# A graph network on one core: order of the work at the start of the node stage and at the end of the attention stage

### What does this kernel compute?

```python
def sage_mean(h, src, dst, W_self, W_neigh, b):
    agg = segment_sum(h[src], dst)
    deg = segment_sum(ones, dst)
    return h @ W_self + (agg / maximum(deg, 1)) @ W_neigh + b

x = layernorm(x + sage_mean(relu(sage_mean(x, ...)), ...))
# attention block
q, k, v, e = x @ Wq + bq, x @ Wk + bk, x @ Wv + bv, edge_attr @ We + be
attn = softmax over the edges of one dst of (q[dst] * (k[src] + e)).sum(-1) / sqrt(128)
out = segment_sum((v[src] + e) * attn, dst) + x @ Wskip + bskip
lin = (layernorm(out) * ln_g + ln_b) @ Wlin + blin
y = elu(lin + x)
x = layernorm(x + y)
```

### What was edited?

In the node phase four things move.

- The split counts (lines 487 to 491, eight small matmuls) go from pass 1 to pass 0, ahead of the wait for ScalarE's `k`.
- VectorE no longer waits for the transposed rows (line 641) in the setup: the two copies are put at the end of its pass 1 (`rows_dve`), so that the first statistics of block 0 stand ahead of them; TensorE still waits for the copies at the end of its pass 1.
- GpSimd does 20 redirections ahead of the passes, before the load of `dst_row`, where it did 12, and then two moves in each of passes 0 to 7, where it did three.
- Behind the passes, the wait for all stores to land at step 0 is divided: half of the queues at step 4, the others at step 8.

In attention's drain, ScalarE's last step (`finished`, line 1707) of a tile goes from the end of a turn to the next turn, behind `turned`, `exponential` and `squared`; VectorE's `final_sum` goes behind the comparison `d_same` (line 1927).

```diff
@@ weights_pe (TensorE)
                 pe.matmul(pb[4][:], C_s[:], Wv_s[:]).then_inc(s_sp, 1)
-                a("k")
-            if it == 1:
                 w("split")
                 for c, at in ((0, 1), (1, 0)):
                     pe.matmul(pb[5][:, 3 * P + c:3 * P + c + 1], split_T[:, at:at + P], fwd[:, P - 1:P], start=True, stop=False)
                     t = pe.matmul(pb[5][:, 3 * P + c:3 * P + c + 1], split_H[:, at:at + P], bwd[:, 0:1], start=False, stop=True)
                 t.then_inc(s_sp, 1)
+                a("k")
+            if it == 1:
                 for h in range(H):
@@ setup_dve (VectorE)
             d("deg", v.reciprocal(rows_f[:, 4, :], deg))
-            p("rows")
+
+        def rows_dve(v):
+
+            v.wait_ge(s_sp, pm["rows"])
             v.tensor_copy(look[:, 1, :], pb[5][:, 0:TILES])
-            d("rows", v.tensor_copy(rdeg[:], pb[5][:, P:P + TILES]))
+            v.tensor_copy(rdeg[:], pb[5][:, P:P + TILES]).then_inc(s_sv, 1)
@@ b_dve, end of a pass
+                if isinstance(it, int) and it == 1:
+                    rows_dve(v)
@@ b_pool (GpSimd)
-        FIRST = 12
+        FIRST = 20
+        SHORT = 8
...
-                for m in range(FIRST + 3 * it, min(FIRST + 3 * it + 3, B_MOVES)):
+                begin = FIRST + 3 * it - min(it, SHORT)
+                for m in range(begin, min(begin + (2 if it < SHORT else 3), B_MOVES)):
                     move(m)
@@ a_dve
-                    if s == 0:
-                        stored(v)
+                    if s == 4:
+                        kept(v, dma_st1, X1_LAG)
+                    if s == 8:
+                        done(v, "b_o")
+                        kept(v, dma_st, OUT_LAG)
@@ d_act (ScalarE)
                 if live(c) and a >= NT:
                     squared(c)
+                if live(d - 1) and a > NT:
+                    finished(d - 1)
...
-
-                if live(d) and a >= NT:
-                    finished(d)
@@ d_dve (VectorE)
-                if live(d) and a >= NT:
-                    final_sum(d)
-
                 if live(b):
                     v.tensor_scalar(d_same[b % 2], dst_row[:, b * P:(b + 1) * P], dst_f[:, b + 1:b + 2], None,
                                     ALU.is_equal).then_inc(step("d_same"), 1)
+
+                if live(d) and a >= NT:
+                    final_sum(d)
```

More of the change, by code:

```diff
@@ L1085, in done, with kept @@
             eng.wait_ge(step(name), CREDIT + B_LAG[name] + b_passes(name))
-        def stored(eng):
-            done(eng, "b_o")
+        def kept(eng, queues, lag):
             for k in range(4):
-                eng.wait_ge(dma_st[k], landed(len(range(k, NBLK + OUT_LAG, 4))))
-                eng.wait_ge(dma_st1[k], landed(len(range(k, NBLK + X1_LAG, 4))))
+                eng.wait_ge(queues[k], landed(len(range(k, NBLK + lag, 4))))
         def a_dve(v):
```

### What does the profiler show before the change?

One profiled execution on the slowest core, in us unless ns is written; L12 is line 12 of the kernel. 1 busy time (PEld: TensorE's weight loads), 2 busy tenths in 40 slices (PEclk: granted clock), 3 DMA queues, 4 the chain that ended last, 5 costly groups with the idle time before them and its releaser, 6 DMA issues. The chain is left out here.

```text
span 1587.8 us, 34839 instructions
## 1 busy us (share of the span) xinstructions
PE 1459.5 (92%) x8665; PEld 1112.5 (70%) x8665; DVE 1295.8 (82%) x6053; ACT 1137.9 (72%) x3197; POOL 1016.8 (64%) x1026
## 2 busy tenths in 40 slices
PE   5899999999999996999599968999999999999984
PEld 4677777777777774888466634777777777777764
DVE  3799999999999997666378845888888888888873
ACT  2699999999999996444267742777777777777763
POOL 5788888888878884776267726466566665665421
PEclk9999999999999997999799989999999999999996
DMA  3856566665544432333179953233333333333210
GB/s 90 179 142 154 150 160 154 149 159 160 167 139 134 138 133 80 92 94 85 51 253 289 287 181 94 85 91 90 85 91 92 91 87 88 91 91 85 67 44 8
DMA packets 144983, 194.61 MB, mean 123 GB/s; under 512 B 27887, under 2 KB 69406, under 8 KB 144854
## 3 DMA queue, kind: packets, MB, share of 16 engines
q1 hardware_dynamic: 117098, 155.29, 31.3%
q0 software_dynamic: 26336, 36.26, 11.3%
q10 hardware_dynamic: 1420, 1.60, 0.3%
HBM read 105.09 MB, written 96.92 MB: 127 GB/s over the span
## 5 line engine op out<-in xcount | busy, mean ns | idle before, releaser
L1466 POOL DMA_INDIRECT big<-x_tab,look x196 | 200.0, 1021 | 92.1 <-issue 58.1
L1483 POOL DMA_INDIRECT out_dram<-big,idx x98 | 100.7, 1027 | 209.2 <-PE pb L1563 69.9
L776 PEld LDWEIGHTS pb<-MG_s,big 128*128 128x128 f32 x784 | 141.6, 190 | 123.6 <-ACT big L818 107.7
L776 PE MATMUL pb<-MG_s,big 128*128 128x256 f32 x784 | 196.3, 393 | 28.5 <-ACT big L818 28.5
L792 ACT ACTIVATE big<-big 128x128 f32<-128x128 f32 x392 | 169.4, 482 | 1.6 <-DVE big L919 1.6
L756 PE MATMUL pb<-Ws1c_s,big 128*128 128x128 f32 x784 | 152.3, 276 | 0.0
L755 PE MATMUL pb<-C_s,big 128*128 128x128 f32 x784 | 152.2, 276 | 0.0
L1802 DVE CUSTOM_DVE_ANT_0 big<-pb,big,zero 128x128 f32<-128x128 f32 x392 | 119.4, 344 | 38.1 <-PE pb L1608 37.7
L1210 POOL DMA_INDIRECT big<-h1e_tab,hidx x98 | 98.0, 999 | 71.0 <-issue 34.1
L946 POOL TENSOR_TENSOR big<-big,cl 128x512 f32<-128x512 f32 x98 | 124.8, 1273 | 27.7 <-DVE big L909 27.6
L1539 PEld LDWEIGHTS pb<-big 128*128 128x128 f32 x792 | 104.0, 192 | 53.9 <-issue 36.6
(11 more groups left out here) (359 smaller groups left out, 4110.6 us busy)
## 6 DMA issues: line engine op xcount, KB each, us to landing
big<-in_x_dram SPq DMA_DIRECT2D x98, 256.0 KB
x_tab<-big SPq DMA_DIRECT2D x98, 256.0 KB
out_dram<-big SPq DMA_DIRECT2D x98, 256.0 KB, 2.2
c_ve<-ve_tab SPq DMA_DIRECT2D x98, 256.0 KB, 2.7
ve_tab<-c_ve SPq DMA_DIRECT2D x66, 256.0 KB
h1e_tab<-a_rows SPq DMA_DIRECT2D x25, 256.0 KB, 2.6
x_tab<-a_rows SPq DMA_DIRECT2D x25, 256.0 KB
big<-in_edge_attr_dram SPq DMA_DIRECT2D x97, 64.0 KB, 1.8
```

The lines of the kernel that those rows point to most:

```text
L776: t = pe.matmul(o, b_x1T[:, r * P:(r + 1) * P], MG_s[:], start=True, stop=True)
L1466: g.indirect_dma_start(out=o, out_offset=None, in_=x1_tab, in_offset=bass.IndirectOffsetOnAxis(ap=look[:, a, j:j + 1], axis=0), bounds_che ...
```

### What were the times without the change?

| what | before |
|---|---|
| time, median of 3 (lowest to highest) | 1589.57 us (1588.47 to 1590.0) |
| profiled execution: its time, its span | 1589.63 us, 1587.8 us |
| busy: TensorE, VectorE, ScalarE, GpSimd | 1459.5, 1295.8, 1137.9, 1016.8 us |
| 40 to 50 us: TensorE, VectorE, ScalarE, GpSimd busy | 7.75, 3.14, 4.69, 3.28 of 10 us |
| 200 to 300 us: the same | 95.92, 98.12, 94.67, 81.22 of 100 us |
| 1500 to 1550 us: the same | 41.29, 37.72, 34.15, 13.61 of 50 us |
| GpSimd's additions (line 946) of passes 2 to 9 start at | 54.05, 59.19, 64.60, 70.08, 75.22, 80.63, 86.10, 91.65 us |
| VectorE's step b_z (line 909) of passes 3 to 9 starts at | 55.71, 61.74, 68.55, 77.79, 84.58, 90.38, 96.13 us |
| attention's products (line 1539) in the drain start at | 1507.86, 1513.42, 1518.67, 1523.90, 1529.48, 1534.79, 1539.96, 1546.58, 1553.33, 1558.29 us |

### What happened to the run time?

The kernel needs nearly the same time, 0.29% less.

The changed kernel takes 1583.62 us (median of 20 executions, 1580.90 to 1586.79) where the kernel before takes 1588.68 us (20 executions, 1585.49 to 1591.15). The ratio is 0.9971, with a 95% interval of 0.9964 to 0.9978, so 3.5 to 5.7 us are gained.

The account below looks back on a forecast made before the run. It took VectorE to bound the node phase and a chain round TensorE, VectorE and ScalarE the drain. From 1589.6 us, 2 for the fill and 3.5 for the drain came off: 1584.1 us, range 1580.5 to 1587.5.

Parts of the forecast that it names:

- GpSimd sets the end of the fill: Node phase's first passes: GpSimd, not earlier statistics, sets the end; first addition about 1.5 us later, near 55.6 us.
- Additions get out of VectorE's way: Node phase's first passes: GpSimd's pass takes 4.0 us instead of 5.4, sparing 3 to 4 of 6.2 us lost.
- the steady place: Node phase's first passes: GpSimd's additions come right behind VectorE's b_z, reached some two passes sooner.
- The net of the fill: Node phase's first passes: later first addition set against fewer hold-ups of VectorE, a gain of about 2 us.
- What the earlier statistics would be worth without the redirections: Node phase's start: counts in pass 0 and earlier statistics bring block 0's first norm some 4 us forward, without setting the end.
- Drain turns of 5.0 us and 3.5 us of gain: Attention's drain: turns of about 5.35 us become about 5.0 over ten turns, gaining 3.5 us.
- the way to the other side: Fill and drain: late first addition not won back, weighted values' chain sets drain turns as before; 1591 us, slower 0.05.
- The sums wait for d_same because of its place: Attention's drain: d_same, behind the statistics, kept TensorE's sums waiting each turn, 0.2 to 0.6 us past the weighted values.
- The tail gives nothing: After attention's drain, and for the later store waits: no gain.

### Why was the prediction right, and where it wasn't?

The forecast was 1584.1 us from 1589.57, 5.5 us less; measured are 1583.62 us from 1588.68 and a gain of 3.5 to 5.7 us. The sum fits partly by luck: the fill gave about 0.5 us more than forecast and the drain 0.6 us less, and of the drain's 2.9 us 1.2 came in one turn that TensorE ran at a lower granted clock before (0.66) and at the full clock after, which the forecast didn't name.

**Main cause.** Two gains add. In the fill (the first passes of the node phase), GpSimd's additions stopped holding VectorE up: VectorE's steps lost 1.9 us to the additions where they had lost 6.2, and with the node phase's changes alone the kernel took 0.9978 of the time before (0.9965 to 0.9992). That rests on two moves a pass in place of three: with three, all else as in the change, the loss was 7.0 us and the kernel slower than before (1.0027, 1.0013 to 1.0041). In attention's drain the turns get shorter: 53.16 us for ten intervals between products that took 56.02, and 53.15 with the drain's changes alone. The trace shows this gain; by time the drain's changes alone measured 0.9991 (0.9979 to 1.0003), which doesn't exclude that they give nothing. From the first redirection to b_z of pass 9 (b_z is VectorE's step that waits for the addition) the fill gives 2.5 us (72.7 to 72.8 against 75.0 to 75.5); with the drain's 2.9 that is 5.4, beside 5.06 between the medians.

**GpSimd sets the end of the fill: right.** It was said that eight redirections more at 1.28 us, less 6.1 us of idle and two moves, put the first addition near 55.6 us and VectorE's first b_z 1 to 2 us later. Measured are 55.58 us and 1.24 us (1.76 us as counted from the first redirection). That the earlier statistics don't count beside it was right as well: with them put back, b_z of pass 9 came at 92.87 us against 92.95 and the ratio was 0.9967.

**Additions get out of VectorE's way: right.** Passes of 3.8 to 4.1 us were measured where 4.0 was said, the steady place came two passes sooner as said, and 4.3 us of hold-ups were spared where 3 to 4 were said. The net of the fill, 2 us in the forecast, is 2.5.

**What the earlier statistics would be worth without the redirections: not seen.** They were said to bring a norm forward that doesn't bound. But with them ScalarE's last weight copy, for which GpSimd waits, ends at 40.52 us in place of 45.49. With 12 redirections and three moves kept, that alone brought b_z of pass 9 to 91.12 us and the time to 0.9965 (0.9952 to 0.9978): the step comes 1.8 us sooner than with the whole change. The 6.1 us of GpSimd's idle time that the extra redirections were to use shrink to 1.55 us by the earlier statistics alone, so most of the redirections' 10.2 us delays the first addition (55.58 us in place of 49.08), and the two moves earn back only a part (1.9 us lost to the additions in place of 6.9). The two halves of the fill's change replace one another; they don't add.

**Drain turns of 5.0 us and 3.5 us of gain: mis-sized.** The six regular turns, from the second products of the drain to the eighth, had taken 5.35 us each; after the change the same six took 5.16 (30.95 us in all), not 5.0. They gave 1.15 us; the last three turns gave 1.7, of which 1.2 in one that ran at the lower clock before (0.66 granted) and at the full clock after; the drain gave 2.9 us in all. Two terms were too large. The earlier copy for the products gains nothing for the weighted values on which the sums depend: they start 1.74 to 1.96 us after the exponential ahead of the copy in those turns before and 1.79 to 2.34 after, as ScalarE's last step only moved to between the two. That their chain keeps its length had been named as the way to the other side. And the wait for d_same was smaller than the 0.2 to 0.6 us a turn that were said: d_same ended 0.06 to 0.16 us behind the weighted values in four of the six turns, and 0.28 and 0.63 in the others. TensorE's sums started 0.29 us behind the weighted values in the mean before and 0.14 after, so that 0.15 of the 0.19 us a turn is this wait.

**The sums wait for d_same because of its place: not needed.** The wait was real and is gone, but moving d_same wasn't what it took. With ScalarE's step moved alone and d_same left behind the statistics, nine of ten turns were as short as with both moves: there too d_same was ready ahead of the weighted values. What stood ahead of it came sooner: ScalarE's copy and the exponential behind it no longer waited for the last step, and VectorE's addition of the final sum took 0.29 us, where it had taken 0.43 to 0.60 in nine turns before. In eight of the nine GpSimd's scatter, which follows the last step, ran beside the addition; but in the last two turns of the kernel before it did so as well, and the addition took 0.29 us, so that the scatter is the reason isn't shown. d_same's move accounts at most for one turn of 1.1 us, by the clock; whether it would have been enough without the other was not tried.

**The tail gives nothing: nearly.** From the last products to the end the profiles with both drain moves took 29.7 to 30.0 us, and before 29.5. In the pair of before and after, TensorE's last sums take 3.5 us after and 2.9 before, as they fall to the lower clock sooner: behind 2.1 us of idle TensorE in the one and 1.8 in the other, the granted clock of the stretch was 0.57 and 0.67. The later store waits are not shown to give anything: with ScalarE's step moved alone the node phase's end waited for a store to land (1.18 us), and yet from the last b_nm3 (the node phase's end) to the second phase's second maximum on VectorE (line 1114) 9.52 us passed, as with the node phase's changes alone.

### What carries over to other kernels?

A step that starts sooner is worth what the last of its followers' waits allows: look at who ends the wait once it has moved, and whether an engine that idled now has work in that idle. Where two engines get in each other's way, the phase between them counts; an engine that is given less to do at the start gets ahead, waits for the other, and then runs beside steps that it doesn't hold up. When an operand comes late, look at what stands ahead of it on its engine before moving it; one move off the chain may free it too.

### What did the runs show of the hardware that wasn't expected?

A VectorE step of four elements a row can take 1.81 us (line 919 before, median 0.15): it started at 69.59 us, 0.49 us ahead of GpSimd's addition, and ended at 71.40, 0.04 us behind the addition's end.

TensorE's granted clock behind a phase's end differs from one execution to another and moves the time by nearly as much as either gain here. From the last b_nm3 to the second phase's second maximum on VectorE (line 1114 before), eight profiles took 9.52 to 11.95 us; three kernels whose node phase is that of before took 11.95, 11.26 and 9.52. TensorE had been idle for 8.4 to 9.4 us before its first sums in that stretch. In the kernel before the window there reads

```profile
629.00:632.00 3.00, 3.00 (x8) 1.68 (x7) 1.72 (x5) 0.00 (x0) 1.99 (x2) 0.50 0.25 76
```

in the changed kernel

```profile
627.00:630.00 3.00, 3.00 (x10) 1.65 (x9) 1.71 (x5) 0.00 (x0) 1.88 (x2) 0.71 0.22 57
```

and with the node phase's changes alone

```profile
625.00:628.00 3.00, 3.00 (x17) 2.00 (x16) 2.02 (x7) 0.93 (x3) 2.32 (x3) 1.00 0.45 141
```

with 11.95, 10.97 and 9.52 us. The profiled pair differs by 6.5 us and the medians by 5.06, and such stretches can be a part of that: between the node phase's end and the drain's start the pair gains 1.9 us. Over the whole of it the four kernels with the new store waits (half of the queues at step 4, the others at step 8) took 874.3 to 875.0 us and the four with the old one 875.5 to 876.9, but in each stretch of which it is made (the first steps, the second phase's start, its length, the way to attention's first products) the two groups overlap; whether the wait has a part in it was not tried by itself and stays open.
